# Order of the waits ahead of multi-wait instructions, and two steps of the late groups three ticks later, in an eight-core attention and feed-forward kernel

## The chip, the cores and the metric

One Trainium2 chip, one program on all 8 cores, one launch. No core talks to another: each computes its own 1024 of the 8192 rows of the output. The metric is the device time of the slowest core, in microseconds (us). Each core has TensorE (PE; PEld is its weight load), VectorE (DVE), ScalarE (ACT), GpSimd (POOL, here mostly a DMA issuer) and SyncE (SP, only a DMA issuer). Each has its own instruction stream, and they meet through semaphores only.

## The reference

Input x is 1 x 8192 x 4096. With ln(x) = (x - mean) / sqrt(var + 1e-5) over the last axis:

- x2 = x + attention(ln(x)): 32 query heads of 128, one shared key head and one shared value head (k = ln(x) @ wk, v = ln(x) @ wv, both 4096 x 128), q = ln(x) @ wq, causal softmax of q k^T / sqrt(128), the result times wo (4096 x 4096).
- out = x2 + ffn(ln(x2)): a base product ln(x2) @ W_base.T + b_base, plus a low-rank part of 8 experts of rank 16 whose two best by a router's softmax are weighted and scaled by 2.

## The kernel before, in words

**Split.** Core i owns the blocks of 16 rows i, i+8, i+16, ...: 64 entries of 16 rows. An entry's 16 rows times 32 heads give 512 query columns. Every core computes keys and values of all rows itself, in 16 groups of 512 rows.

**Stages.** (1) Own rows: statistics on DVE, normalising on ACT, transposes on PE. (2) Queries: 64 halves of 32 matmuls (L523), and between them the first 8 groups of keys and values ("early" groups, L500 and L502). (3) Attention, with the other 8 groups ("late" groups) computed inside it. (4) Output product and residual, then the feed-forward part: 128 units of 32 matmuls (L702), each closed by one addition on DVE (L1183) and a store; the normalising, transposing, router and expert steps run beside them.

**Attention.** A batch is two key tiles of 128 rows against one entry's 512 query columns; there are 1056 batches, and the loops of PE, ACT and DVE all run over the same batch number, called a tick. Within tick b the PE issues scores(b) (two matmuls L619, and at an edge a mask matmul L622) into one of three PSUM buffers `big`, then weighted(b-3) (L633, the exponentials times the values, accumulated in one bank `ppv` over a whole entry), then where due denominators(e) (L641, which also takes one of the three buffers), then one step of the late group. ACT issues exponentials(b) (L811): it reads the scores' buffer and writes 1024 columns into a ring `uring` of 8 slots. DVE adds the exponentials up (add_quad L1012, end_sum L1029 to L1044), inverts the denominators (L1058, L1060), copies the finished weighted sum out of PSUM (copy_weighted L1052) and multiplies the two (L1066, L1070). The tick of each DVE and PE step that is not one per batch is fixed at build time (`sum_ticks`, `weighted_ticks`). The first weighted() of an entry waits (d_pv) for the copy of the entry before, since both use `ppv`.

**Late groups.** Each of the 8 has a window of 117 ticks, from tick 12 on; `late_tick` gives its offset. Offsets: 1 to 29 squares on DVE (L936) and 6 to 34 statistics on PE (L461, L463); 35 the copy of the sums on ACT (L757); 39 their spread by four matmuls in 32-bit on PE (L554, L555, in one of the three buffers) and the variance on DVE (L948 to L952); 43 the inverse deviation on ACT, two activations (L765 Ln, L767 Exp); 48 the scaled mean on DVE (L956); 41 to 72 one key matmul per tick (L576); 72 the keys on DVE (L961, L963); 77 to 108 one value matmul per tick (L585); 108 the values on DVE (L972, L976); 113 and 114 their transposes and copy.

**Waits.** `wait_ge` puts a wait of its own into the engine's stream, ahead of the instruction; several waits are several such instructions, in the order of the code. For an exponential those are L806 (scores there), L809 (slot read by the weighted sum) and L810 (slot read by the addition). For the first weighted() of an entry they are L627 (exponentials there) and L629 (bank copied). For add_quad L1008 (exponentials) and L1010 (the addition before). Semaphores are named p_ for those that PE raises, a_ for ACT, d_ for DVE, c_ for DMAs.

## Time and profile before

| what | before |
|---|---|
| time, median of 3 runs | 2821.99 us (2820.09 to 3293.84) |
| the profiled execution's own time | 2820.01 us |
| its span, slowest core (3) | 2818.5 us |
| spans of the 8 cores | 2799.9 to 2818.5 us |
| granted TensorE clock, mean of core 3 | 0.987 |
| PE busy | 2696.1 us (96%) |
| DVE busy | 1552.9 us (55%) |
| ACT busy | 1422.3 us (50%) |
| chain that ended last, by engine | PE 78%, DMA 8%, DVE 6%, issue 4%, ACT 4% |

The profile is of one execution, on its slowest core; the times are its microseconds from the span's start. A row of a group of instructions gives line, engine, operation, what is written and read, shapes, count, busy time, mean length of one, then the engine's idle time just before them and whose end closed it. "issue" is time for which the profile shows no other reason. The attention stage lies between 654 and 1862 us.

### The profile page before, as it was taken

What the parts mean: (1) busy time and instruction counts of PE and PEld (TensorE: products, weight loads), DVE (VectorE), ACT (ScalarE), POOL (GpSimd) and SP (SyncE); (2) the same over time, 40 slices, a digit from 0 to 9 for tenths busy, and PEclk for the clock granted to TensorE, in tenths of its full rate; (3) what the DMA queues carried; (4) which work ended last, traced back from release to release, by engine and by line L of the source; (5) the groups of instructions that cost most, each with busy time, mean ns of one, the idle gap of its engine ahead of it and who ended that gap; (6) DMA issues with size and microseconds to landing.
All of it is one profiled execution on the core that took longest, in us unless ns stands there. A gap on an engine that the chain in (4) does not pass through costs nothing.

```text
span 2818.5 us, 42118 instructions; the slowest of 8 cores (2799.9 to 2818.5 us)
## 1 busy us (share of the span) xinstructions
PE 2696.1 (96%) x13151; PEld 1204.5 (43%) x13151; DVE 1552.9 (55%) x2220; ACT 1422.3 (50%) x1570; POOL 126.5 (4%) x245
## 2 busy tenths in 40 slices
PE   3999999998899999999999999998999998999999
PEld 2444444443343444434343434343444454544444
DVE  6676666766888877776868676641212233312111
ACT  6443334334798999999999999930000121100000
POOL 0000000000000000000000001000100000011000
PEclk8999999999999999999999999999999999999999
DMA  9977767656030303021120202449677679399822
GB/s 269 150 114 123 124 105 133 120 96 105 1 61 1 61 1 61 16 46 29 32 46 16 45 1 42 79 83 186 150 166 167 163 185 219 93 171 186 183 77 68
DMA packets 77030, 280.05 MB, mean 99 GB/s; under 512 B 8720, under 2 KB 9104, under 8 KB 62864
## 3 DMA queue, kind: packets, MB, share of 16 engines
q0 software_dynamic: 33616, 176.24, 36.7%
q1 hardware_dynamic: 38592, 84.33, 10.0%
q10 hardware_dynamic: 4608, 16.78, 2.0%
q8 instruction: 115, 1.88, 0.3%
q14 instruction: 99, 0.81, 0.1%
HBM read 417.89 MB, written 33.55 MB: 160 GB/s over the span
## 4 chain that ended last, share of the span: by engine, by line
PE 78%; DMA 8%; DVE 6%; issue 4%; ACT 4%; DVEq 0%; SPq 0%; ACTq 0%; POOL 0%; POOLq 0%
PE big L702 27%; PE big L523 13%; PE bank L633 13%; PE big L619 13%; DMA xres<-xown 3%; ACT uring L811 3%; PE bank L585 2%; DMA qr<-xown 2%; PE big L500 2%; PE big L502 2%; PE bank L576 2%; DMA xres<-x2scr 1%; DMA wq<-wqh 1%; PE big L641 1%; DVE kwork L1012 1%
## 5 line engine op out<-in xcount | busy, mean ns | idle before, releaser
L811 ACT ACTIVATE uring<-big,shift 128x1024 bf16<-128x1024 f32 (+1 forms) x1056 | 1091.8, 1120 | 98.7 <-PE big L619 79.6
L619 PE MATMUL big<-qr,KV 128*128 128x512 bf16 x2080 | 632.8, 381 | 20.3 <-ACT uring L811 9.9
L702 PE MATMUL big<-xnT,qr 128*128 128x512 bf16 x2816 | 619.4, 380 | 7.6 <-DVE xsum L1183 7.5
L633 PE MATMUL bank<-uring,KV 128*128 128x512 bf16 x2080 | 605.0, 380 | 18.5 <-DVE praw L1052 17.7
L523 PE MATMUL big<-xnT,wq 128*128 128x512 bf16 x2048 | 458.6, 382 | 10.8 <-DMA wq<-wqh 5.5
L702 PEld LDWEIGHTS big<-xnT,qr 128*128 128x128 bf16 x2816 | 275.1, 98 | 338.2 <-issue 12.6
L1183 DVE TENSOR_TENSOR xsum<-big,xres 128x512 f32<-128x512 f32 x128 | 88.5, 691 | 566.3 <-PE big L709 212.6
L619 PEld LDWEIGHTS big<-qr,KV 128*128 128x128 bf16 x2080 | 189.4, 98 | 315.1 <-issue 133.1
L633 PEld LDWEIGHTS bank<-uring,KV 128*128 128x128 bf16 x2080 | 201.7, 98 | 273.3 <-issue 37.1
L523 PEld LDWEIGHTS big<-xnT,wq 128*128 128x128 bf16 x2048 | 200.5, 99 | 253.9 <-issue 22.8
L1012 DVE TENSOR_TENSOR kwork<-kwork,uring 128x2048 bf16<-128x2048 bf16 x204 | 249.5, 1223 | 66.4 <-ACT uring L811 63.7
L702 PE MATMUL big<-KV,qr 128*128 128x512 bf16 x1280 | 282.4, 381 | 0.1
L1012 DVE TENSOR_TENSOR kwork<-uring 128x2048 bf16<-128x2048 bf16 x144 | 176.1, 1223 | 106.2 <-ACT uring L811 105.4
L930 DVE TENSOR_TENSOR masks<-masks,kwork 128x512 f32<-128x512 f32 x240 | 166.2, 692 | 116.2 <-ACT kwork L751 116.2
L841 ACT ACTIVATE lnvn<-mvn,epst 128x1 f32<-128x1 f32 x8 | 2.4, 297 | 381.1 <-DVE negmu L1194 380.6
L702 PEld LDWEIGHTS big<-KV,qr 128*128 128x128 bf16 x1280 | 125.5, 98 | 151.4 <-issue 2.9
L751 ACT ACTIVATE kwork<-qr 128x512 f32<-128x512 bf16 x128 | 80.6, 630 | 127.5 <-DVE masks L930 92.8
L751 ACT ACTIVATE kwork<-xe 128x512 f32<-128x512 bf16 x128 | 80.8, 631 | 100.6 <-DVE masks L930 100.6
L1029 DVE TENSOR_TENSOR kwork<-kwork 128x1024 bf16<-128x1024 bf16 x144 | 99.6, 692 | 28.8 <-DVE kwork L1012 22.0
L585 PE MATMUL bank<-xnT 128*128 128x512 bf16 x256 | 97.0, 379 | 0.0
L576 PE MATMUL bank<-xnT 128*128 128x512 bf16 x256 | 97.0, 379 | 0.0
L741 ACT CAST qr<-big 128x512 bf16<-128x512 f32 x64 | 37.1, 579 | 108.2 <-PE big L523 108.2
(142 smaller groups left out, 1820.8 us busy)
## 6 DMA issues: line engine op xcount, KB each, us to landing
wq<-wqh POOLq DMA_DIRECT2D x32, 1024.0 KB, 11.2
xnT<-xt POOLq DMA_DIRECT2D x32, 1024.0 KB, 8.1
xnT<-woh POOLq DMA_DIRECT2D x48, 512.0 KB, 23.1
xnT<-wbh POOLq DMA_DIRECT2D x40, 512.0 KB, 24.6
qr<-xown SPq DMA_DIRECT2D x8, 2048.0 KB, 21.5
qr<-xt POOLq DMA_DIRECT2D x16, 1024.0 KB, 9.8
xe<-xt POOLq DMA_DIRECT2D x16, 1024.0 KB, 10.3
xres<-xown SPq DMA_DIRECT2D x64, 256.0 KB, 8.5
```

Of the source, the lines that this page charges most:

```text
L523: ins = t.matmul(qps[hid % 2], wq[ot % 2][:, c * 128:(c + 1) * 128], xnT[:, c * 1024 + hh * 512:c * 1024 + (hh + 1) * 512], start=(c == 0) ...
L576: ins = t.matmul(kvb, wkv_late(c, 0), xl[jq % NL][:, (c % 8) * 512:(c % 8 + 1) * 512], start=(c == 0), stop=(c == NCHUNK - 1))
L585: ins = t.matmul(kvb, wkv_late(c, 1), xl[jq % NL][:, (c % 8) * 512:(c % 8 + 1) * 512], start=(c == 0), stop=(c == NCHUNK - 1))
L619: ins = t.matmul(to, key_tile(j), qr[:, 4096 + e * 512:4096 + (e + 1) * 512], start=True, stop=not masks)
L633: ins = t.matmul(ppv, value_tile(j), u_t(b, 1, i), start=(j == 0), stop=(j == e))
L702: ins = t.matmul(yps[n % NB], raw3[:, tt, c * 128:(c + 1) * 128], ws[s % 3][:, c * 512:(c + 1) * 512], start=(c == 0), stop=(c == 31 and s ...
L751: s.activation(sqf, xe[j % 2][:, r * 512:(r + 1) * 512], AF.Square, bias=0.0, scale=1.0).then_inc(a_sqf, 1)
L811: s.activation(u_t(b, len(tiles)), big[BUF["scores", b]][:, 0:n], AF.Exp, bias=shift[:], scale=SCALE).then_inc(a_exp, 1)
L930: v.tensor_tensor(kC if last else accs, accs, sqf, OP.add).then_inc(d_as, 1)
L1012: v.tensor_tensor(tsum, x, u_t(first + 2 * i, 4), OP.add).then_inc(d_red, 1)
L1029: v.tensor_tensor(half, x[:, 0:1024], x[:, 1024:2048], OP.add).then_inc(d_t, 1)
L1183: v.tensor_tensor(xsum[n % 2][:], yps[n % NB], xres[n % 2][:], OP.add).then_inc(d_y, 1)
```

## The change

Two things. At instructions with several waits, the order of the waits is changed, so that the one named as met last stands last; no wait is added or taken away. And the inverse deviation of the late groups (ACT, two activations) is issued at offset 46 in place of 43, the scaled mean (DVE) at offset 51 in place of 48. No instruction other than these is moved, and no DMA is touched.

```diff
@@ -162,7 +162,7 @@
 STAT_AT = {6 + 4 * part: part for part in range(8)}
 STAT_COPY_AT, MEANS_AT, VARIANCE_AT = 35, 39, 39
 KEY_AT = {41 + c: c for c in range(NCHUNK)}
-INVERSE_AT, SCALED_MEAN_AT, KEYS_AT = 43, 48, 72
+INVERSE_AT, SCALED_MEAN_AT, KEYS_AT = 46, 51, 72
 VALUE_AT = {77 + c: c for c in range(NCHUNK)}
 VALUES_AT, TRANSPOSES_AT, VALUE_COPY_AT = 108, 113, 114
 
@@ -609,10 +609,10 @@
                         t.wait_ge(d_k, NEARLY)
                     if b == 2:
                         t.wait_ge(d_v, NEARLY)
-                    free_buffer("scores", b)
                     if e % 4 == 0 and e in tiles:
                         t.wait_ge(d_k, e // 4 + 1)
                         t.wait_ge(a_vt, e // 4 + 1)
+                    free_buffer("scores", b)
                     for i, j in enumerate(tiles):
                         to = big[BUF["scores", b]][:, i * 512:(i + 1) * 512]
                         masks = [m for m, on in ((padneg, j == 0), (diagneg, j == e)) if on]
@@ -624,19 +624,19 @@
 
                 def weighted(b):
                     e, tiles = BATCHES[b]
-                    t.wait_ge(a_exp, b + 1)
+                    if b == 0:
+                        t.wait_ge(d_v, NEARLY)
                     if b == FIRST_BATCH[e] and e >= 1:
                         t.wait_ge(d_pv, e)
-                    if b == 0:
-                        t.wait_ge(d_v, NEARLY)
+                    t.wait_ge(a_exp, b + 1)
                     for i, j in enumerate(tiles):
                         ins = t.matmul(ppv, value_tile(j), u_t(b, 1, i),
                                        start=(j == 0), stop=(j == e))
                     ins.then_inc(p_pv, 1)
 
                 def denominators(e):
+                    free_buffer("den", e)
                     t.wait_ge(d_red, END_STEP[SUMS_BY[e + 1] - 1] + 1)
-                    free_buffer("den", e)
                     for k in range(SUMS_BY[e], SUMS_BY[e + 1]):
                         ins = t.matmul(big[BUF["den", e]][:, 0:512], ones[:], red[k % NRED][:],
                                        start=(k == SUMS_BY[e]), stop=(k == SUMS_BY[e + 1] - 1))
@@ -752,8 +752,8 @@
                                  bias=0.0, scale=1.0).then_inc(a_sqf, 1)
 
                 def copy_stats(g):
+                    s.wait_ge(d_v, g)
                     s.wait_ge(p_st, g - NEARLY + 1)
-                    s.wait_ge(d_v, g)
                     s.copy(kA[:], kvb).then_inc(a_st, 1)
 
                 def copy_mean(g):
@@ -803,11 +803,11 @@
                 def exponentials(b):
                     e, tiles = BATCHES[b]
                     n = len(tiles) * 512
-                    s.wait_ge(p_sc, b + 1)
                     old = before_in_slot(b)
                     if old is not None:
                         s.wait_ge(p_pv, old + 1)
                         s.wait_ge(d_red, STEP_OF[old] + 1)
+                    s.wait_ge(p_sc, b + 1)
                     s.activation(u_t(b, len(tiles)), big[BUF["scores", b]][:, 0:n], AF.Exp, bias=shift[:],
                                  scale=SCALE).then_inc(a_exp, 1)
 
@@ -956,19 +956,19 @@
                     v.tensor_tensor(kB[:], kB[:], kC[:], OP.mult).then_inc(d_mr, 1)
 
                 def keys(g):
+                    v.wait_ge(d_mr, g + 1)
                     v.wait_ge(p_k, g + 1)
-                    v.wait_ge(d_mr, g + 1)
                     v.tensor_tensor(kA[:], k_bank(g), kC[:], OP.mult).then_inc(d_kr, 1)
                     v.wait_ge(d_kr, g + 1)
                     v.scalar_tensor_tensor(KV[:, g * 512:(g + 1) * 512], kB[:], negS[:, 0:1], kA[:],
                                            OP.mult, OP.add).then_inc(d_k, 1)
 
                 def values(g):
+                    v.wait_ge(d_k, g + 1)
                     if g < NEARLY:
                         v.wait_ge(p_v, g + 1)
                     else:
                         v.wait_ge(p_vq, 4 * (g - NEARLY) + 4)
-                    v.wait_ge(d_k, g + 1)
                     v.tensor_tensor(kA[:], v_bank(g), kC[:], OP.mult).then_inc(d_vr, 1)
                     v.wait_ge(d_vr, g + 1)
                     if g >= 1:
@@ -1005,9 +1005,9 @@
                 def add_quad(n):
                     k, i = STEPS[n]
                     first = SUMS[k][1]
-                    v.wait_ge(a_exp, first + 2 * i + 2)
                     if n >= 1:
                         v.wait_ge(d_red, n)
+                    v.wait_ge(a_exp, first + 2 * i + 2)
                     x = u_t(first, 4) if i == 1 else tsum
                     v.tensor_tensor(tsum, x, u_t(first + 2 * i, 4), OP.add).then_inc(d_red, 1)
 
@@ -1017,11 +1017,11 @@
                     k = STEPS[n][0]
                     e, first, size, pair, single = SUMS[k]
                     rest = first + 2 * size
-                    v.wait_ge(a_exp, last_batch(k) + 1)
+                    if k >= NRED:
+                        v.wait_ge(p_den, SUMS[k - NRED][0] + 1)
                     if n >= 1:
                         v.wait_ge(d_red, n)
-                    if k >= NRED:
-                        v.wait_ge(p_den, SUMS[k - NRED][0] + 1)
+                    v.wait_ge(a_exp, last_batch(k) + 1)
                     to = red[k % NRED][:]
                     half = tsum[:, 0:1024] if size else u_t(rest, 2)
                     if size:
@@ -1046,15 +1046,15 @@
 
 
                 def copy_weighted(e):
-                    v.wait_ge(p_pv, FIRST_BATCH[e + 1])
                     if e >= 1:
                         v.wait_ge(d_raw, e)
+                    v.wait_ge(p_pv, FIRST_BATCH[e + 1])
                     v.tensor_copy(praw[:], ppv).then_inc(d_pv, 1)
 
                 def invert(e):
-                    v.wait_ge(p_den, e + 1)
                     if e >= 1:
                         v.wait_ge(d_raw, e)
+                    v.wait_ge(p_den, e + 1)
                     v.transpose(sinv[:], big[BUF["den", e]][:, 0:512]).then_inc(d_rec, 1)
                     v.wait_ge(d_rec, e + 1)
                     v.reciprocal(inv16[:].unsqueeze(2),
@@ -1175,11 +1175,11 @@
                         v.tensor_tensor(xres[n % 2][:], xres[n % 2][:], biasb[s % 3][:],
                                         OP.add).then_inc(d_xb, 1)
                         v.wait_ge(d_xb, n - 63)
-                    v.wait_ge(p_y, n + 1)
                     if n >= 2:
                         v.wait_ge(c_sum[n % 2], 16 * (n // 2))
                     if 2 <= n < 66:
                         v.wait_ge(d_bs, n - 1)
+                    v.wait_ge(p_y, n + 1)
                     v.tensor_tensor(xsum[n % 2][:], yps[n % NB], xres[n % 2][:],
                                     OP.add).then_inc(d_y, 1)
                     if s < 8:
```

## Rows read from the trace of the kernel before

**Rows 1.** The page's first part: busy time, share of the span, instructions.

```profile
PE 2696.1 (96%) x13151; PEld 1204.5 (43%) x13151; DVE 1552.9 (55%) x2220; ACT 1422.3 (50%) x1570; POOL 126.5 (4%) x245
```

**Rows 2.** Busy time of each engine in the middle of the attention stage.

```profile
core 3: us, PE busy (x) PEld busy (x) DVE busy (x) ACT busy (x) POOL busy (x), PEclk, DMA share, GB/s
...
740.00:1752.00 1012.00, 988.22 (x4789) 421.27 (x4790) 770.21 (x956) 947.18 (x930) 22.71 (x43) 1.00 0.16 31
```

**Rows 3.** One line's instructions, L809, a wait of the exponentials on ACT.

```profile
L809 ACTq EVENT_SEMAPHORE  x1048: 17/17/17, 660.6 to 1857.0; - x175
```

**Rows 4.** Groups by line: own-engine results awaited with none or one wait behind.

```profile
L963 DVE SCALAR_TENSOR_TENSOR KV<-kwork,negS 128x512 bf16<-128x512 f32 x16 | 12.0, 751 | 1.7
...
L976 DVE SCALAR_TENSOR_TENSOR vT<-kwork,negS 128x512 bf16<-128x512 f32 x16 | 12.0, 752 | 2.7 <-DVE kwork L972 2.6
...
L767 ACT ACTIVATE kwork<-kwork 128x512 f32<-128x512 f32 x16 | 10.1, 630 | 1.5
```

**Rows 5.** One line, L858 (ACT), what its idle time ended with: us, times.

```profile
  ACT negmurn L847: 0.4, 2
```

**Rows 6.** Timeline, one copy on DVE and the matmuls behind it, one wait.

```profile
976.10 0.69 DVE L1052 COPY praw<-bank 128x512 f32<-128x512 f32 x1
...
976.93 1.24 PE L633 MATMUL bank<-uring,KV 128*128 128x512 bf16 x5 [1.06 <-DVE praw L1052]
```

**Rows 7.** Timeline, one exponential and the scores behind it, two more waits.

```profile
1499.53 1.25 ACT L811 ACTIVATE uring<-big,shift 128x1024 bf16<-128x1024 f32 x1
...
1501.14 0.38 PE L619 MATMUL big<-qr,KV 128*128 128x512 bf16 x1
```

**Rows 8.** Who waited for whom, whole span: us in total, times, longest.

```profile
DVE kwork L1012 <- ACT uring L811: 169.1, 165, 2.7
...
ACT uring L811 <- PE big L619: 79.6, 110, 3.4
...
DVE kwork L1029 <- DVE kwork L1012: 22.0, 121, 0.5
...
PE bank L633 <- DVE praw L1052: 17.7, 23, 2.6
```

**Rows 9.** Groups by line: both forms of add_quad, with idle time before.

```profile
L1012 DVE TENSOR_TENSOR kwork<-kwork,uring 128x2048 bf16<-128x2048 bf16 x204 | 249.5, 1223 | 66.4 <-ACT uring L811 63.7 <-issue 0.8
L1012 DVE TENSOR_TENSOR kwork<-uring 128x2048 bf16<-128x2048 bf16 x144 | 176.1, 1223 | 106.2 <-ACT uring L811 105.4 <-issue 0.2
```

**Rows 10.** Chain of waits, pieces (start, us, what): first and last of each passage.

```profile
656.16 0.02 ACT uring L811
...
681.09 1.11 PE bank L633 x4
...
727.06 1.23 DVE kwork L1012
...
1660.11 0.02 DVEq L1008
...
1667.13 1.46 PE bank L633 x6
...
1853.65 0.04 ACT uring L811
...
1867.48 0.02 DVEq L1055
```

**Rows 11.** Timeline, third late group, offsets 43 to 48.

```profile
1012.28 0.71 ACT L765 ACTIVATE kwork<-kwork,epst 128x512 f32<-128x512 f32 x1
...
1013.49 0.59 PE L619 MATMUL big<-qr,KV 128*128 128x512 bf16 x2
...
1014.86 0.59 PE L619 MATMUL big<-qr,KV 128*128 128x512 bf16 x2 [0.56 <-ACT uring L811]
...
1015.87 0.59 PE L619 MATMUL big<-qr,KV 128*128 128x512 bf16 x2 [0.20 <-ACT uring L811]
```

**Rows 12.** Timeline, seventh late group, offset 47.

```profile
1539.73 0.59 PE L619 MATMUL big<-qr,KV 128*128 128x512 bf16 x2 [0.78 <-ACT uring L811]
```

## The prediction

> **What bounds the kernel.** I read the page first, then the busy time by stretch, then who waited for whom, then the chain of waits piece by piece. PE is busy 96% of the span [rows 1], and in the middle of the attention stage 988.2 of 1012.0 us at full granted clock [rows 2]; ACT is busy 947.2 us of the same stretch. So PE sets the pace nearly everywhere, ACT follows closely, and what a wait is worth depends on whether PE sits idle at its end. The 79.6 us for which ACT sat idle for scores in 110 instances [rows 8] are mostly not PE's loss: ACT has caught up with PE and waits for it. The losses to look for are PE's own: 17.7 us in 23 instances before the first weighted sum of an entry, until the copy by DVE [rows 8], and the places where PE waits for an exponential [rows 11, 12]. All changed lines but the order ahead of the output's addition (L1183) and of the early groups' keys and values lie in the attention stage.
>
> **What one wait behind costs.** Each wait is an instruction of its own in the engine's stream; L809 appears 1048 times with 17 ns each [rows 3]. When a wait is met last and others stand behind it, those are passed only afterwards. On DVE an own result awaited with nothing behind costs 1.7/16 = 0.106 us of idle time (L963), with one wait behind it 2.7/16 = 0.169 us (L976; 15 of its 16 have one) [rows 4]: 0.065 us each, after a sixteenth is allowed for. On ACT it is 1.5/16 = 0.094 us with nothing behind (L767) [rows 4] and 0.4/2 = 0.20 us with two behind (L858) [rows 5]: 0.055 us each. On PE the copy ends at 976.10 + 0.69 = 976.79 and the matmul starts at 976.93, 0.14 us later, with nothing behind [rows 6]; the exponential ends at 1499.53 + 1.25 = 1500.78 and the scores start at 1501.14, 0.36 us later, with two behind [rows 7]: 0.11 us each. The Trainium skill's Perfetto Trace Analysis (section DVE / Act Engine Instruction) speaks against any gain on DVE and ACT: it puts the semaphore wait into a queue behind the sequencer and lets the instruction go once all its semaphores are satisfied, so that order would be free. By that rule the first three terms below would be 0 (rival 4); the 0.20 against 0.094 us speak for the other reading.
>
> **The terms.** A term counts only where the chain of waits passes, since elsewhere something else is late.
>
> 1. Exponentials (L811). The scores stood first with two waits behind; now they stand last. The chain passes from PE to an exponential 27 times, first at 656.16, last at 1853.65 [rows 10]: 27 x 2 x 0.055 = -3.0 us.
> 2. First weighted sum of an entry (L633). Here the change puts the exponentials last, though 23 stalls were ended by the copy [rows 8]: one wait comes to stand behind it. The chain passes there 18 times, 681.09 to 1667.13 [rows 10]: 18 x 0.11 = +2.0 us (23 x 0.11 = +2.5 if every stall pays). Queued behind this wait on PE are the entry's held-back weighted sums and then the late group's matmul and the next scores, so ACT and DVE get theirs later as well.
> 3. Additions that waited for an exponential (L1012, L1041): the chain passes 11 times from ACT to DVE, from 727.06 to 1660.11 apart from one at the start [rows 10]: 11 x 0.065 = -0.7 us. Where the addition before is met last (L1012), a wait now stands behind it. Of the 172.6 us of idle time before L1012, 169.1 are closed by ACT and 1.0 by "issue"; the other 2.5 us at 0.106 are 24 instances [rows 9]: between 0 and +1.6 us; I take four of them, +0.3, as DVE has idle time in the stretch [rows 2]. In end_sum (L1029) one wait stood behind the addition before and one will; the 22.0/121 = 0.18 us [rows 8] stay.
> 4. The rest, costed together: denominators after the sum (L641), inversion after the denominators (L1058, last passage at 1867.48 [rows 10]), keys after their matmuls (L961), the scores at a new tile (L619, two waits behind), the output's last addition. Six passages of 0.065 to 0.22: -0.6 us. In the output stage the addition shortens by 0.07 to 0.2 us per unit, but PE has four banks in turn and does not wait for it. In the early groups keys and values each get 0.065 us longer on DVE (8 x 2); the query matmuls of PE cover it, and without that cover it would be +1.0.
> 5. The move. Two activations of 0.71 and 0.63 us [rows 4, 11] come between exponentials. At offset 43 ACT has just been starved by the four 32-bit matmuls of offset 39, one of three buffers was lent to them, and PE runs short ticks. PE then stalls for an exponential: third late group, scores start at 1013.49, 1014.86 and 1015.87 where three matmuls of 0.216 us, 0.65 us, stood between: 0.72 + 0.36 = 1.1 us [rows 11]; seventh group 0.78 us by the row and about 0.9 from start to start [rows 12]; the first 0.6, the other five together about 0.6 by the same spacing, which is my estimate from these rows. Sum 3.2 us. Three ticks later an entry's held-back weighted sums (six or more matmuls, 1.3 us) fall into the ticks after it in the first, third and seventh group and give ACT its time back. A stall of the size of the smallest stays possible in each group. Bounds: -3.2 if all go, +1.6 if as many stalls of 0.2 us arise in all eight; I take -2.6, nearest to the rows of the two large ones. The scaled mean keeps its 5 ticks behind, the keys still 21 ticks away; DVE's 0.69 us merely come in three ticks later. No DMA and no queue of SP or POOL is passed.
> 6. Overlap: about six of the 27 passages of term 1 lie just ahead of the stalls of term 5, and what is gone can't be shortened: +0.6 us.
>
> Sum: -3.0 + 2.0 - 0.7 + 0.3 - 0.6 - 2.6 + 0.6 = -4.0 us. The profiled execution took 2820.0 us (span 2818.5 and 1.5 around it), so 2816.0 by its measure; it lies 2.0 below the median of 2822.0, so I forecast a median of **2818.0 us**.
>
> **Rivals.**
> 1. PE paces and nothing comes of it. A stall that ends 0.11 us earlier lets PE run into the next one (a copy by DVE) that much sooner, and the move only shifts the stalls. For it: PE at 988 of 1012 us [rows 2], and 79.6 us of idle ACT that cost nothing. Against it: the chain does pass 27 times. Time 2822.0.
> 2. Slower, by one mechanism: the wait behind the copy, at L633. Each of 23 stalls gets 0.11 longer (+2.5), and since PE is then late for the scores too, term 1 is eaten; with the additions' +1.6 it is 2822.0 + 4.1 = 2826.1. It decides if a passage of term 1 is worth less than 2.0/27 = 0.07 us to PE in place of 0.11, and the move brings nothing.
> 3. More than forecast: the exponential starts earlier at all 110 idle instances [rows 8], and ACT's smaller lag removes PE's later stalls before they appear. 110 x 0.11 = -12.1, with +2.0, -0.4, -0.6 and -2.6 of the other terms: -13.7, of which I allow no more than two thirds since most of these instances lie where PE never waits for ACT: 2813.
> 4. The change doesn't do what it says: order is free on DVE and ACT, as the page named above has it. Then terms 1 and 3 vanish, the rest is +2.0 - 0.4 - 2.6 = -1.0: 2821.0. At three places it does not do it anyway: at L633, at part of L1012, and in the early groups the wait put last is not the one met last.
>
> **How the numbers follow.** Forecast (2814.5 to 2820) 0.55, rival 1 0.15, rival 2 0.12, rival 3 0.13, rival 4 0.05. The median of three executions has moved by 2 us already (2820.1 and 2822.0), so the range goes from 2811 to 2825: it leaves out the far half of rivals 2 and 3. Two per cent, about what a measurement of this kernel can tell from no change, is 56 us; no case comes near. Within 2%: 0.98; faster 0.01, slower 0.01 for something outside the profile.
>
> **What the profile after would show.** Term 1: fewer us of ACT idle for L619, by about 0.11 per instance. Term 2: the start of L633 after the end of L1052 goes from 0.14 to 0.25 us, and its 17.7 us grow by 2 to 3. Term 3: L1012 behind an addition goes from 0.106 to 0.17 us of idle time, behind an exponential it falls. Term 5: no idle time of PE before L619 just after L765 and L767 in the third and seventh group. The forecast is wrong if the attention stage (654 to 1862 us) shortens by less than 2 or more than 7 us, or if the gap behind L1052 stays at 0.14.

## The result, and the profile after

The changed kernel took 2817.61 us (median of 20 runs), the kernel before on the same chip 2822.86 us (median of 20). The ratio is 0.9984 [0.9977, 0.9991], a gain of 4.5 us with an interval of 2.5 to 6.5 us. It lies far within the 2% that count as no change. Comparisons leave disturbed runs out, so a ratio can differ a little from that of two medians.

First the spans of the cores, since they show what the slowest core's time can tell. The view gives each core's span and mean granted clock in the profiled execution, whose own time was 2816.79 us.

```profile
core 1: 2800.1 us, clock 0.992
...
core 7: 2815.2 us, clock 0.993
```

The cores lie 15 us apart while the change is worth 4.5 us. A part of the change can therefore not be read from a total time. The traces offer a finer measure: from the start of the scores of batch 51 (the later part of the attention stage) to the start of the last weighted sum at L633. The granted clock is 1.00 in it. The stretch was taken from one execution of each kernel, as the median of the six cores whose matmul records are complete. These six lie within 0.2 us of one another in the changed kernel, 0.45 in the kernel before, 0.2 to 0.7 in most other runs, 0.9 in waits_only and 1.1 in copy_four_behind. Some traces come from another chip, but batches that an edit doesn't touch have the same length there (285 to 302: 21.46 us before and in dve_only). Its two ends, from the timeline of the kernel after, core 7 (start us, duration us, engine, line, output and input, count, idle time before):

```profile
736.81 0.59 PE L619 MATMUL big<-qr,KV 128*128 128x512 bf16 x2
...
1857.06 0.59 PE L633 MATMUL bank<-uring,KV 128*128 128x512 bf16 x2 [0.41 <-ACT uring L811]
```

The second row is a group of two matmuls; the later one starts 0.216 us after the first, at 1857.28. So the stretch is 1857.28 - 736.81 = 1120.5 us on this core. The median of the six cores is 1120.56 after (1120.47 to 1120.67) and 1123.03 before (1122.8 to 1123.25): **2.47 us shorter**. The batches 0 to 51 ahead of it scatter from 82 to 87 us between cores of one execution. Their medians, 84.14 before and 83.61 after, carry little. The whole attention stage went from 1207.17 to 1204.14 us, by 3.0 us. That lies within the interval of the total gain, 2.5 to 6.5 us. What is left of the 4.5 us, 1.5 us, I attribute to nothing. The stages ahead of and behind attention scatter by 8 us and more between cores, so what the new order is worth at the output's addition (L1183) and in the early groups can't be read from any run here.

| | stretch from batch 51, us | against before |
|---|---|---|
| before | 1123.03 | |
| after | 1120.56 | -2.47 |
| only the order of waits changed | 1121.24 | -1.79 |
| only the move | 1122.32 | -0.71 |

The two halves add up to -2.50 us, so they hardly touch one another. The ranges over the cores do not overlap: waits_only took 1121.09 to 1122.01 us, move_only 1122.15 to 1122.66, before 1122.80 to 1123.25.

The groups by line of the kernel after show little else that moved (busy us, mean ns, then idle us before and what ended it):

```profile
L811 ACT ACTIVATE uring<-big,shift 128x1024 bf16<-128x1024 f32 (+1 forms) x1056 | 1090.7, 1122 | 96.6 <-PE big L619 82.8
L619 PE MATMUL big<-qr,KV 128*128 128x512 bf16 x2080 | 631.0, 380 | 16.6 <-ACT uring L811 7.7
...
L633 PE MATMUL bank<-uring,KV 128*128 128x512 bf16 x2080 | 604.8, 380 | 22.7 <-DVE praw L1052 17.9
```

and the same three of the kernel before:

```profile
L811 ACT ACTIVATE uring<-big,shift 128x1024 bf16<-128x1024 f32 (+1 forms) x1056 | 1091.8, 1120 | 98.7 <-PE big L619 79.6 <-PE big L622 11.1 <-PE bank L633 4.2
L619 PE MATMUL big<-qr,KV 128*128 128x512 bf16 x2080 | 632.8, 381 | 20.3 <-ACT uring L811 9.9 <-DVE sinv L1058 4.1 <-PE bank L463 2.6
...
L633 PE MATMUL bank<-uring,KV 128*128 128x512 bf16 x2080 | 605.0, 380 | 18.5 <-DVE praw L1052 17.7 <-ACT uring L811 0.8
```

Busy times agree to about 1 to 2 us. PE's idle time before the scores falls by 3.7 us (20.3 to 16.6), and its idle time before the weighted sums rises by 4.2 (18.5 to 22.7). That is the trade which the prediction's first and fifth term on one side and its second on the other describe. The two pages show different cores and the whole span, so what a part was worth must be read from the stretch, not from these sums.

### The profile page after: what moved, and what is told of

Read it like the earlier page. It is cut to its first block, busy times and chain, and to the rows that moved or that the text cites. A ratio compares the mean times of both kernels' runs of the same rounds, so it can differ in the third digit from the quotient of the medians.

```text
span 2815.2 us, 42118 instructions; the slowest of 8 cores (2800.1 to 2815.2 us)
## 1 busy us (share of the span) xinstructions
PE 2691.2 (96%) x13151; PEld 1205.2 (43%) x13151; DVE 1553.6 (55%) x2220; ACT 1420.9 (50%) x1570; POOL 127.0 (5%) x245
## 3 DMA queue, kind: packets, MB, share of 16 engines
q8 instruction: 115, 1.88, 0.3%
## 4 chain that ended last, share of the span: by engine, by line
PE 78%; DMA 9%; DVE 6%; issue 3%; ACT 3%; DVEq 0%; SPq 0%; ACTq 0%; POOL 0%; POOLq 0%
PE big L702 26%; PE bank L633 14%; PE big L619 14%; PE big L523 13%; DMA xres<-xown 3%; PE bank L585 2%; ACT uring L811 2%; DMA qr<-xown 2%; PE bank L576 2%; PE big L500 2%; PE big L502 2%; DMA xres<-x2scr 2%; DMA wq<-wqh 1%; PE big L641 1%; DVE kwork L1012 1%
## 5 line engine op out<-in xcount | busy, mean ns | idle before, releaser
L811 ACT ACTIVATE uring<-big,shift 128x1024 bf16<-128x1024 f32 (+1 forms) x1056 | 1090.7, 1122 | 96.6 <-PE big L619 82.8
L619 PE MATMUL big<-qr,KV 128*128 128x512 bf16 x2080 | 631.0, 380 | 16.6 <-ACT uring L811 7.7
L633 PE MATMUL bank<-uring,KV 128*128 128x512 bf16 x2080 | 604.8, 380 | 22.7 <-DVE praw L1052 17.9
L1183 DVE TENSOR_TENSOR xsum<-big,xres 128x512 f32<-128x512 f32 x128 | 88.5, 691 | 539.3 <-DMA xres<-xown 198.0
L619 PEld LDWEIGHTS big<-qr,KV 128*128 128x128 bf16 x2080 | 190.1, 98 | 307.1 <-issue 119.2
L633 PEld LDWEIGHTS bank<-uring,KV 128*128 128x128 bf16 x2080 | 201.3, 98 | 277.4 <-issue 41.8
L1012 DVE TENSOR_TENSOR kwork<-kwork,uring 128x2048 bf16<-128x2048 bf16 x204 | 249.4, 1223 | 66.7 <-ACT uring L811 62.6
L1012 DVE TENSOR_TENSOR kwork<-uring 128x2048 bf16<-128x2048 bf16 x144 | 176.0, 1222 | 97.6 <-ACT uring L811 97.1
L1029 DVE TENSOR_TENSOR kwork<-kwork 128x1024 bf16<-128x1024 bf16 x144 | 99.6, 692 | 27.8 <-DVE kwork L1012 19.9
## 6 DMA issues: line engine op xcount, KB each, us to landing
qr<-xown SPq DMA_DIRECT2D x8, 2048.0 KB, 22.5
```

Source lines behind the costliest of these rows:

```text
L619: ins = t.matmul(to, key_tile(j), qr[:, 4096 + e * 512:4096 + (e + 1) * 512], start=True, stop=not masks)
L633: ins = t.matmul(ppv, value_tile(j), u_t(b, 1, i), start=(j == 0), stop=(j == e))
L811: s.activation(u_t(b, len(tiles)), big[BUF["scores", b]][:, 0:n], AF.Exp, bias=shift[:], scale=SCALE).then_inc(a_exp, 1)
L1012: v.tensor_tensor(tsum, x, u_t(first + 2 * i, 4), OP.add).then_inc(d_red, 1)
L1029: v.tensor_tensor(half, x[:, 0:1024], x[:, 1024:2048], OP.add).then_inc(d_t, 1)
L1183: v.tensor_tensor(xsum[n % 2][:], yps[n % NB], xres[n % 2][:], OP.add).then_inc(d_y, 1)
```

## Experiments: the halves, and the two waits that matter

**Only the order of waits** (label waits_only): the offsets of before in the kernel after.

```diff
-INVERSE_AT, SCALED_MEAN_AT, KEYS_AT = 46, 51, 72
+INVERSE_AT, SCALED_MEAN_AT, KEYS_AT = 43, 48, 72
```

> The changed kernel with the two late-group steps back at offsets 43 and 48: the order of the waits alone. My terms 1 to 4 give -2.0 us against the kernel before, and the attention stage (first L619 to last L633, 1207.2 us in the median of the eight cores of before, 1204.1 after) should be near 1205.2. Rival 1 (PE paces, order is worth nothing): 1207. Rival 4 (order is free): 1207 too, and ACT's idle time per wait for scores unchanged. Rival 2 (the wait behind the copy decides): 1208 to 1210. In the segment of batches 753 to 770 of before (22.2 us) nothing should change.

Measured: 2815.66 us, ratio 0.9984 [0.9973, 0.9994]; the stretch -1.79 us against before.

**Only the move** (move_only): the kernel before with the offsets of after.

```diff
-INVERSE_AT, SCALED_MEAN_AT, KEYS_AT = 43, 48, 72
+INVERSE_AT, SCALED_MEAN_AT, KEYS_AT = 46, 51, 72
```

> The kernel before with the two late-group steps at offsets 46 and 51: the move alone. My term 5 gives -2.6 us: attention stage 1204.6. If the waits carried the gain instead, 1206 to 1207. The segments of the first, third and seventh late group (batches 51 to 68, 285 to 302, 753 to 770) should shorten by 0.6, 1.1 and 0.9 us; the traces of before and after show +0.2, -0.3 and -0.8 there, so I now expect about -1.4 us in all, that is 1205.8.

Measured: 2823.67 us, ratio 1.0016 [0.9979, 1.0053]; the stretch -0.71 us. So the order of waits makes most of the gain in the stretch, and the move a quarter of what I had counted on.

**Exponentials alone** (exp_only): in the kernel before, the wait for the scores goes behind the two others, and nothing else changes.

```diff
                     n = len(tiles) * 512
-                    s.wait_ge(p_sc, b + 1)
                     old = before_in_slot(b)
                     if old is not None:
                         s.wait_ge(p_pv, old + 1)
                         s.wait_ge(d_red, STEP_OF[old] + 1)
+                    s.wait_ge(p_sc, b + 1)
```

> The kernel before with the order changed at the exponentials (L811) alone. Term 1 says -3.0 us: attention stage 1204.2. Rival 1: 1207. Rival 3 (every idle instance of ACT counts): 1198 or less. ACT's start after the end of the scores goes from about 0.21 to about 0.10 us in each instance where ACT was idle.

Measured: 0.9988 [0.9941, 1.0035] by total time, which decides nothing; the stretch 1119.84 us, **-3.19**.

The same exponential (offset 40 of the third late group) in two timelines. Before:

```profile
1007.23 0.59 PE L619 MATMUL big<-qr,KV 128*128 128x512 bf16 x2
...
1008.03 1.11 ACT L811 ACTIVATE uring<-big,shift 128x1024 bf16<-128x1024 f32 x1 [0.83 <-PE big L619]
```

After:

```profile
1007.59 0.59 PE L619 MATMUL big<-qr,KV 128*128 128x512 bf16 x2
...
1008.28 1.11 ACT L811 ACTIVATE uring<-big,shift 128x1024 bf16<-128x1024 f32 x1 [0.73 <-PE big L619]
```

From the start of the scores to the start of the exponential it is 0.80 us before and 0.69 after: 0.11 us for the two waits that stood behind, 0.055 each. ACT's idle time in the brackets says the same, 0.83 against 0.73. The place is no exception: over the pairs of unmasked scores for which ACT waited, the median from the start of the second matmul to the exponential is 0.587 us before, and 0.477 both in exp_only and after. Batch by batch, from the start of each batch's scores, exp_only runs ahead of the kernel before in 38 steps of 0.07 to 0.25 us, most of them 0.11; seven are given back within two batches.

**The wait for the copy put last** (copy_last): the kernel after, with the order of before at L633, where the copy stands behind the exponential.

```diff
-                    if b == 0:
-                        t.wait_ge(d_v, NEARLY)
+                    t.wait_ge(a_exp, b + 1)
                     if b == FIRST_BATCH[e] and e >= 1:
                         t.wait_ge(d_pv, e)
-                    t.wait_ge(a_exp, b + 1)
+                    if b == 0:
+                        t.wait_ge(d_v, NEARLY)
```

> The changed kernel with one order restored: at the first weighted sum of an entry (L633) the copy's wait stands last again. Term 2 says 18 passages of 0.11 us come back: -2.0 us against the changed kernel, attention stage 1202.1, and the gap from the end of L1052 to the start of L633 is 0.14 us again. If those stalls are set by something else whose end does not move with them, 1204. Rival 2 in its strong form: -2.5 and more.

Measured: ratio 0.9967 [0.9955, 0.9979]; the stretch 1118.62 us, **-1.94 against after** and -4.41 against before. One copy and the sums behind it, first in the kernel after:

```profile
976.50 0.69 DVE L1052 COPY praw<-bank 128x512 f32<-128x512 f32 x1
...
977.45 1.24 PE L633 MATMUL bank<-uring,KV 128*128 128x512 bf16 x5 [1.27 <-ACT uring L811]
```

then in copy_last:

```profile
978.48 0.69 DVE L1052 COPY praw<-bank 128x512 f32<-128x512 f32 x1
...
979.32 1.45 PE L633 MATMUL bank<-uring,KV 128*128 128x512 bf16 x6 [1.17 <-DVE praw L1052]
```

The copy ends at 977.19 in the first, and PE starts 0.26 us later (0.252 by the unrounded records). In the second it ends at 979.17 and PE starts 0.15 us later (0.146). The one wait behind it costs PE 0.106 us. The bracket in the kernel after is also a lesson in reading. It names an exponential, L811, though the one awaited had been done long before. The profile names the awaited semaphore that was raised last before the start. By the records a later exponential of ACT ended at 977.36, after the copy and ahead of PE's start, and it raised the same semaphore. The answer on who ended L633's idle time (us, times) in the kernel after shows where the copy's stalls went:

```profile
  DVE praw L1052: 17.9, 18
  ACT uring L811: 4.6, 8
```

17.9 us in 18 instances looks as if the copy cost what it did before [rows 8]. With the 4.6 us that now stand mostly under another name the sum is 22.5, where both names had 17.7 + 0.8 = 18.5 before. Batch by batch the kernel after loses the 1.94 us against copy_last in steps of 0.07 to 0.14 us and one of 0.27, sixteen in all.

## Experiments: more waits than there were

The first two multiply the suspected cost. An effect that is real must grow with it.

**Four met waits behind the scores** (exp_four_behind): the kernel after, with waits that are met already put behind the wait for the scores of nearly every exponential.

```diff
                     s.wait_ge(p_sc, b + 1)
+                    if old is not None:
+                        for _ in range(2):
+                            s.wait_ge(p_pv, old + 1)
+                            s.wait_ge(d_red, STEP_OF[old] + 1)
```

> The changed kernel with four more waits, all of them met already, behind the scores' wait of every exponential. The stretch from the start of batch 51's scores to the start of the last weighted sum took 1123.0 us before and 1120.6 after (eight cores within 0.3). Two waits behind were worth 3.2 us there (1119.8 for the order of the exponentials alone). If each wait behind costs 0.055 us at a fixed number of passages (27), four cost +6.0: 1126.6. If the cost grows as ACT falls further behind PE, more: ACT is then the later engine in more ticks, and I would see 1130 and above. If PE paces and ACT's lag is free: below 1123.

Measured: 2819.15 us in one run; the stretch 1128.09 us, **+7.53 us** against after, 1.88 for each wait behind. With two behind it had been 3.19, 1.6 each. That is 1.5 us more than the linear 1126.6, and short of the 1130 of the other case. The same place in its timeline (the line numbers have moved by four):

```profile
1007.56 0.59 PE L619 MATMUL big<-qr,KV 128*128 128x512 bf16 x2
...
1008.47 2.91 ACT L815 ACTIVATE uring<-big,shift 128x1024 bf16<-128x1024 f32 x3 [0.95 <-PE big L619]
```

0.91 us from start to start against 0.69 after: 0.22 us for four, again 0.055 each. The price of the single wait is constant. The cost over the price, which stands for the number of places where PE pays it, grew from 3.19/0.11 = 29 to 7.53/0.22 = 34. The same four waits put ahead of the scores' wait were not run, but a rival, that more instructions slow ACT as such, can be read off: among full exponentials that follow one another within 0.15 us, the median from start to start is 1.01 us in both kernels. The added waits cost only where ACT waits for scores.

**Four met waits behind the copy** (copy_four_behind): the order of copy_last, and behind the copy the exponential's wait four times over.

```diff
+                    t.wait_ge(a_exp, b + 1)
+                    if b == FIRST_BATCH[e] and e >= 1:
+                        t.wait_ge(d_pv, e)
                     if b == 0:
                         t.wait_ge(d_v, NEARLY)
                     if b == FIRST_BATCH[e] and e >= 1:
-                        t.wait_ge(d_pv, e)
-                    t.wait_ge(a_exp, b + 1)
+                        for _ in range(4):
+                            t.wait_ge(a_exp, b + 1)
```

> The changed kernel with four waits, all met, behind the copy's wait at the first weighted sum of an entry (the changed kernel has one there, the run with the copy last none). With none the stretch was 1118.6 us, with one 1120.6: 1.94 us for one. Linear: 1118.6 + 4 x 1.94 = 1126.4. The gap from the end of L1052 to the start of L633 is 0.14 us with none; at 0.11 each it should be 0.57 to 0.58. If the stalls' number changes (more entries late as the wait grows), more than 1127.

Measured: 2826.37 us in one run; the stretch 1129.72 us, **+11.1 us** against copy_last where I expected 7.8. The gap behind the copy is 0.569 us by most of the records: (0.569 - 0.146)/4 = 0.106 us for each wait, as for one. The expectation failed by the number of places. In terms of the price, one wait cost 1.94/0.106 = 18 of them, four cost 11.1/0.423 = 26. Batch by batch against copy_last there are 17 steps of 0.42 to 0.59 us, and some 15 smaller ones of 0.1 to 0.3, mostly at places that had cost nothing. Copies that used to end just in time now make PE late. Who ended the idle time before the sums (us, times; three lines further down in this kernel):

```profile
  ACT uring L814: 18.2, 19
  DVE praw L1055: 12.5, 9
```

30.7 us in 28 instances, with the copy's and the repeated waits' name together, against 22.5 us in 26 after.

**The orders on DVE alone** (dve_only): the kernel before with the orders of after in the two kinds of additions (L1012; L1029 and L1041), the copy (L1052) and the inversion (L1058).

```diff
-                    v.wait_ge(a_exp, first + 2 * i + 2)
                     if n >= 1:
                         v.wait_ge(d_red, n)
+                    v.wait_ge(a_exp, first + 2 * i + 2)
...
-                    v.wait_ge(p_den, e + 1)
                     if e >= 1:
                         v.wait_ge(d_raw, e)
+                    v.wait_ge(p_den, e + 1)
```

> The kernel before with the new order at the four steps of DVE alone (add_quad, end_sum, copy_weighted, invert). My term 3 and the inversion of term 4: -0.7 + 0.3 - 0.1 = -0.5 us, stretch 1122.5. The run with all orders, against that of the exponentials and the copy, leaves 0.5 us for these and the denominators together, so 1122.4 to 1122.8. If DVE's order is worth nothing, 1123.0; if the 24 additions met by the addition before weigh, up to 1124.6.

Measured: 2816.98 us in one run; the stretch 1122.54 us, -0.49. Together: -3.19 (exponentials) + 1.94 (copy) - 0.49 (DVE) = -1.74 us, against -1.79 for all orders at once. Hardly anything of the half with the waits is left over; the orders at the denominators and the scores (L641, L619) were not run alone.

## Experiments: a version in which the last one met does stand last

**Met last stands last** (met_last): copy_last, and two more places on DVE, edited together. In end_sum the sum's own previous addition, awaited by `d_red`, goes last, since that one ended 22.0 us of idle time before L1029 [rows 8]. In the normalisation the own transposition (`d_rb`) goes behind the copy's wait.

```diff
+                    v.wait_ge(a_exp, last_batch(k) + 1)
                     if n >= 1:
                         v.wait_ge(d_red, n)
-                    v.wait_ge(a_exp, last_batch(k) + 1)
...
-                    v.wait_ge(d_rb, e + 1)
                     v.wait_ge(d_pv, e + 1)
+                    v.wait_ge(d_rb, e + 1)
```

> The changed kernel with the wait last that the trace shows met last at three more places: the copy at L633 (as in the run with the copy last), the addition before at end_sum (L1029 to L1041: it ended 121 idle times of before), and the own transpose at L1070. My theory (what counts is the wait met last on the path of the chain): the copy comes 0.065 us earlier for each sum on its way and again at L1070, so the stretch is 1.0 to 2.5 us below 1118.6, about 1117. Rival (DVE has slack there): 1118.6. Time against the kernel before: -9 to -11 us by the stretch and the 0.5 us of the first 51 batches.

Measured: 2809.49 us against 2817.89 of the kernel before in the same comparison, ratio 0.9972 [0.9961, 0.9983]; the stretch 1117.09 us, -1.53 against copy_last.

Then the place of the inverse deviation, in this better kernel. Three runs change the two offsets alone; the first of them goes back to those of before:

```diff
-INVERSE_AT, SCALED_MEAN_AT, KEYS_AT = 46, 51, 72
+INVERSE_AT, SCALED_MEAN_AT, KEYS_AT = 43, 48, 72
```

> The same with the late groups' two steps back at offsets 43 and 48. So far the move was worth 0.7 us with either order, since in the third group the stall before L619 (1.1 us) came back as a stall before L633, until the copy (0.87 us). If the copy caps the move, then with a copy that comes earlier the move is worth more, 0.8 to 1.2 us, so this run is at 1118 and up. If not, exactly 0.7 above the run with the move.

and with 49, 54 and with 52, 57:

> The same at offsets 49 and 54. In the third and seventh group the held-back weighted sums have just gone, so their stalls should be gone; in the first group they fall into offset 49 itself. By place: 1115.5 to 1116.3. By the other theory 1117.1 to 1117.6.

> The measured order at all places, with the late groups' two steps at offsets 52 and 57. The move by three ticks took away the stalls for an exponential of the third group (1.1 us), but 0.6 us of them came back at offset 49, where the denominators hold one of the three buffers and the scores wait for the exponential that the two activations pushed back. If place is all, offsets 52 and 57 lie behind that: the stretch is 1117.6 (offset 43) less 0.5, 1.0 and 0.8 us for the first, third and seventh group, so 1115.3. If a stall of the same size comes back wherever the 1.35 us of ACT are put, 1117.1 to 1117.6.

| offsets | stretch, us | ratio to before |
|---|---|---|
| 43, 48 | 1117.58 | 0.9971 [0.9960, 0.9983] |
| 46, 51 | 1117.09 | 0.9972 [0.9961, 0.9983] |
| 49, 54 | 1116.94 | two runs only |
| 52, 57 | 1118.41 | 0.9982 [0.9971, 0.9993] |

From 43 to 46 the move is worth 0.49 us here, less than the 0.8 to 1.2 expected and less than the 0.7 of the other case. So an earlier copy doesn't free the move. Offsets 49 and 54 met neither expectation (1115.5 to 1116.3, or 1117.1 and more), and their 0.15 us against 46 is less than the cores differ. At 52 the move costs 1.3 us against 46, where I had expected a gain or no change. Batch by batch the same picture comes out each time: moving on helps in some groups and hurts in others. From 43 to 49 the batches of the first group's window (51 to 129) shorten by 0.55 us, those of the third (285 to 302) by 0.74, of the seventh (753 to 770) by 0.83, but those of the fifth (519 to 536) grow by 0.90. At 52 the fifth group in the timeline of met_last_52, core 2, shows how:

```profile
1277.36 0.69 DVE L1052 COPY praw<-bank 128x512 f32<-128x512 f32 x1 [0.46 <-PE bank L633]
...
1279.29 0.71 ACT L765 ACTIVATE kwork<-kwork,epst 128x512 f32<-128x512 f32 x1
...
1280.09 0.63 ACT L767 ACTIVATE kwork<-kwork 128x512 f32<-128x512 f32 x1
...
1280.33 0.81 PE L641 MATMUL big<-red,ones 128*128 128x512 bf16 x3
1280.62 3.11 ACT L811 ACTIVATE uring<-big,shift 128x1024 bf16<-128x1024 f32 x3
...
1281.87 0.59 PE L619 MATMUL big<-qr,KV 128*128 128x512 bf16 x2 [0.52 <-ACT uring L811]
```

The two activations have fallen on the end of an entry. There the denominators (L641) take one of the three score buffers from the ring. The scores at 1281.87 need a buffer whose exponential was pushed behind L765 and L767, and PE sits for 0.52 us.

**Each group its own offset** (met_last_by_group): the first, third and seventh late group at 49 and 54, where those groups gained, the others at 46 and 51.

```diff
-VALUE_AT = {77 + c: c for c in range(NCHUNK)}
+LATER = {g: 3 * (g in (8, 10, 14)) for g in range(16)}; VALUE_AT = {77 + c: c for c in range(NCHUNK)}
...
-                    if o == INVERSE_AT:
+                    if o == INVERSE_AT + LATER[g]:
...
-                    if o == SCALED_MEAN_AT:
+                    if o == SCALED_MEAN_AT + LATER[g]:
```

> The measured order at all places, and the late groups' two steps at offsets 49 and 54 in the first, third and seventh group only, at 46 and 51 in the other five. Offsets 49 and 54 everywhere gave 0.6 + 0.4, 0.5 and 0.1 us in those three and lost 0.9, 0.3 and 0.2 in the fifth, sixth and second, in all 0.15 us. If place is a matter of each group's own entry edges, the stretch is 1117.1 - 1.6 = 1115.5; if the losses of one group are the gains of another passed on, 1117. Against the kernel before, by the time: -9 us where the run with one offset had -8.

Measured: 2811.57 us against 2826.33 of the kernel before in the same comparison, ratio 0.9961 [0.9946, 0.9976]; the stretch 1115.43 us, as expected (1115.5). It is 7.6 us shorter in the stretch than before, three times the change's own 2.47, and has the lowest ratio of all versions run, though its interval overlaps that of copy_last (0.9967). The third group in its timeline has no stall of PE left at the place of [rows 11]:

```profile
1014.70 0.59 PE L641 MATMUL big<-red,ones 128*128 128x512 bf16 x2
...
1015.13 0.38 PE L576 MATMUL bank<-xnT 128*128 128x512 bf16 x1
...
1015.35 0.59 PE L619 MATMUL big<-qr,KV 128*128 128x512 bf16 x2
...
1016.86 0.59 PE L633 MATMUL bank<-uring,KV 128*128 128x512 bf16 x2
1017.05 0.71 ACT L765 ACTIVATE kwork<-kwork,epst 128x512 f32<-128x512 f32 x1
...
1017.50 0.59 PE L619 MATMUL big<-qr,KV 128*128 128x512 bf16 x2
...
1017.85 0.63 ACT L767 ACTIVATE kwork<-kwork 128x512 f32<-128x512 f32 x1
1017.93 0.59 PE L633 MATMUL bank<-uring,KV 128*128 128x512 bf16 x2
...
1018.58 0.59 PE L619 MATMUL big<-qr,KV 128*128 128x512 bf16 x2
```

The denominators come first, the two activations after them, and PE runs at 0.216 us a matmul throughout.

## Why the prediction was right, and where it was not

The forecast was 2818.0 us and -4.0 us; measured were 2817.61 and -4.5, with an interval of 2.5 to 6.5. The time was hit, but in part by luck. One term of the sum, the move, was forecast at nearly four times what it brought, and the stage that the terms are about gained 3.0 us by the traces, 2.5 of them in the stretch. The scatter between runs covered the difference. Of the two marks of a wrong forecast, neither came: the stage shortened by more than 2 and less than 7 us, and the gap behind L1052 did not stay at 0.14.

**Term 1, exponentials: -3.0 forecast, -3.19 measured** alone. The price (0.055 us a wait) held. The number of places came out close, 27 forecast and 29 as cost over price, though the two don't count the same: the 27 are of the whole stage, and three of the chain's passages lie ahead of the stretch. Its mark did not hold: I had named "fewer us of ACT idle for L619, by about 0.11 per instance". The row of 79.6 us in 110 instances became this in exp_only (us, times, longest):

```profile
ACT uring L811 <- PE big L619: 80.6, 113, 3.5
```

and 82.8 us in 116 in the changed kernel.
The single gap did shrink, 0.83 to 0.73. But ACT finishes 0.11 us earlier too and then waits for PE from that point on, also where it used to arrive just in time. A start and an end that are both earlier leave the idle time between them as it was. What shrank is the lag from the scores' start to the exponential's start, 0.80 to 0.69 us, and PE's idle time behind exponentials. A mark for such a term should have been the lag.

**Term 2, the wait behind the copy: +2.0 forecast, +1.94 measured** (after against copy_last). The gap went from 0.146 to 0.252 us, as forecast. The 17.7 us of [rows 8] were to grow by 2 to 3; the idle time under both names grew by 4.0, from 18.5 to 22.5. The wait behind the copy is not all of that. In copy_last, which doesn't have it, the copy alone still ends this much (us, times, longest):

```profile
PE bank L633 <- DVE praw L1052: 20.5, 23, 2.7
```

20.5 - 17.7 = 2.8 us more than before. In exp_only, where nothing changed at L633, it is 21.1 us in 24. PE reaches the copy earlier, since the exponentials are earlier, and waits there for a part of what it won. The mark was therefore a poor one: it mixes the new wait with the gains of the other terms.

**Terms 3 and 4, additions and the rest: -1.0 forecast in sum, about -0.5 measured.** The DVE orders alone gave -0.49. The mark at L1012 held: behind its own previous addition the idle time is now 0.17 us, in the third group at 1011.98:

```profile
1011.98 1.23 DVE L1012 TENSOR_TENSOR kwork<-kwork,uring 128x2048 bf16<-128x2048 bf16 x1 [0.17 <-DVE kwork L1012]
```

and the whole form lists 3.3 us under that name. That the other order in end_sum, with the copy of the normalisation, is worth another 1.53 us I had not seen: term 3 says "the 22.0/121 = 0.18 us [rows 8] stay", which was right for this change and a gain left lying.

**Term 5, the move: -2.6 forecast, -0.71 measured. This step was mis-sized.** What was to go did go. Batch by batch, counting the steps above 0.06 us, move_only gains 0.58 us in the first group, 1.1 in the third, 0.94 in the seventh and 0.7 in the others, some 3.3 in all where I had 3.2. Wrong was what comes back: 2.4 us, where I had left 0.6. In the seventh group the stall of 0.9 us [rows 12] is gone, 0.22 came back, and those batches (753 to 770) shorten by 0.72. In the third group the 1.1 us of [rows 11] went as well, but a later stall took their place. Its timeline in move_only, core 2:

```profile
1016.21 0.68 DVE L1052 COPY praw<-bank 128x512 f32<-128x512 f32 x1
...
1016.37 0.59 PE L619 MATMUL big<-qr,KV 128*128 128x512 bf16 x2
...
1017.02 0.72 ACT L765 ACTIVATE kwork<-kwork,epst 128x512 f32<-128x512 f32 x1
1017.04 1.46 PE L633 MATMUL bank<-uring,KV 128*128 128x512 bf16 x6
...
1017.84 0.63 ACT L767 ACTIVATE kwork<-kwork 128x512 f32<-128x512 f32 x1
...
1018.33 0.59 PE L641 MATMUL big<-red,ones 128*128 128x512 bf16 x2
1018.37 3.16 ACT L811 ACTIVATE uring<-big,shift 128x1024 bf16<-128x1024 f32 x3
...
1018.76 0.38 PE L576 MATMUL bank<-xnT 128*128 128x512 bf16 x1
...
1019.61 0.59 PE L619 MATMUL big<-qr,KV 128*128 128x512 bf16 x2 [0.47 <-ACT uring L811]
```

PE now reaches the copy sooner. Two matmuls from 1016.37 last to 1016.80, the sums start at 1017.04: 0.24 us until the copy. Then the single matmul of 1018.76 is through at 1018.98, and the scores wait until 1019.61: 0.63 us, for an exponential that L765 and L767 had pushed back, while the denominators hold a third buffer. 0.24 + 0.63 = 0.87 us came back of 1.08. In the first group 0.58 us went, 0.87 came one batch later and 0.15 more after another eight. By the batches the third group kept 0.21 us of gain, the first lost 0.44 (51 to 129), the second and the fifth won 0.11 and 0.18. I had argued that the entry's held-back weighted sums (1.46 us here) "give ACT its time back"; the denominators, which follow them at once, take the buffer that this time was to fill. My other bound had a stall of 0.2 us in each group; a single one can be three times that, though the sum stayed inside the bounds.

In the seventh group the kernel's schedule has the denominators at offset 47, one tick behind the activations, and in the third at 48, two ticks behind. The seventh in the kernel after:

```profile
1539.78 0.72 ACT L765 ACTIVATE kwork<-kwork,epst 128x512 f32<-128x512 f32 x1
...
1540.10 1.03 PE L641 MATMUL big<-red,ones 128*128 128x512 bf16 x4
1540.59 0.63 ACT L767 ACTIVATE kwork<-kwork 128x512 f32<-128x512 f32 x1
...
1541.13 2.10 ACT L811 ACTIVATE uring<-big,shift 128x1024 bf16<-128x1024 f32 x2
1541.18 0.59 PE L619 MATMUL big<-qr,KV 128*128 128x512 bf16 x2
...
1542.37 0.59 PE L619 MATMUL big<-qr,KV 128*128 128x512 bf16 x2
```

The scores at 1541.18 follow without idle time. They start while the first exponential behind the two activations has just begun, so they can't have waited for it. With one of three buffers lent they take that of the scores two batches earlier, and the exponential of those was issued ahead of L765. In the third group, one tick later, the same buffer is that of the first exponential behind L767, and PE waits for it. The next scores of the seventh group need a pushed one too, but by 1542.37 it has just ended, and they are 0.1 us late. The fifth group at offset 52, with its denominators at 54, has the third's distance of two ticks and the same kind of stall. The denominators are also different in number (two matmuls in the third group, four in the seventh), which gives ACT more time in the seventh; neither was tested apart.

**Term 6, overlap: +0.6 forecast, about 0 measured.** The halves add up to -2.50 us, both at once gave -2.47.

**The rivals.** Rival 1, PE paces and nothing comes of it, is out: three single edits moved the stretch by -3.19, -1.94 and -0.49 us, each to where no core's value overlaps that of the kernel it is held against. Its second half, that the move only shifts the stalls, describes the third and first group. Rival 2, slower by the wait behind the copy, had the right mechanism at the right price (+1.94), but term 1 was not eaten by it. Rival 3, more than forecast, is out at 29 places rather than 73 or more. Rival 4, order is free, is out: the Trainium skill's Perfetto Trace Analysis (section DVE / Act Engine Instruction) has an instruction of DVE or ACT go on from its wait queue once all its semaphores are satisfied. By that rule exp_only would have been as long as before, and exp_four_behind as long as after. They measured -3.19 and +7.53 us, so for the waits of this kernel the measurement decides against that reading. These waits are instructions of their own ahead of the activation [rows 3]; one instruction that carries several semaphores itself was not measured.

## What to carry to other kernels

Where an instruction has several waits, put last the one that ends stalls of the pacing engine by the list of waits, not the one that seems later in general; its worth is about the places on the chain, times the waits behind, times the price of one, and more where the waits are many enough to make new places. Check it by the lag from the producer to the consumer or by a stretch on which the cores agree, since idle sums mix in other gains. Follow an activation moved out of one stall to the next entry's end and the buffer lent there, group by group, and ask which exponential the scores behind it need: one offset for all eight groups was worth 0.49 us, and two offsets 2.15 (1117.58 to 1115.43).

## What the runs showed of the hardware that I had not expected

The price of a wait that is met already and stands behind the last one differs by engine and hardly varies: 0.055 us on ACT (two: 0.11, four: 0.22), 0.106 on PE (one: 0.252 - 0.146, four: 0.569 - 0.146), and 0.07 on DVE (one: 0.17 against 0.10 behind the addition before). It is twice as dear on PE, the engine that paces, as on ACT. The effect on the time is not proportional: +1.94 us for one wait behind the copy, +11.1 for four. Most surprising was that total idle time of an engine says nothing about such a change: ACT's idle time for scores was 79.6 us before and 80.6 in exp_only, whose one edit was to lower it and gained 3.19 us.
